# Moving the first pair's low product of a fused attention and RWKV kernel one TensorE stop up

## The chip, the cores and the metric

The kernel runs on 8 cores of one Trainium2 chip, each with its own 4 of the 32 samples; the cores don't talk to each other. The time is device microseconds of the slowest core. All operands are fp32, except those of the matmuls whose result nobody reads.

## What is computed

Two layers, one behind the other. Each sample is 64 tokens of 256 channels.

Layer 0 is a cross attention: `xn = groupnorm(input)`, `q = Wq xn + bq`, `k, v = Wkv context + bkv`, for each of 8 heads `att = softmax(q k)`, `y = att v`, and `input + Wo y + bo`. The 256 columns are the positions, the 64 rows the channels.

Layer 1 is an RWKV block. Its beginning is what the change touches:

```
xa  = ln(x) * ln1_w + ln1_b
sx  = concat(state row, xa[:, :-1]) - xa          # "difference"
xxx = xa + sx * maa_x                             # "sum"
t   = tanh(xxx @ maa_w1)                          # "low product", "low tanh"
m_j = t_j @ maa_w2[j]                             # "mix", j = w, k, v, r, g
x_j = xa + sx * (maa_j + m_j)
```

From these come decay, k, v, r and a gate, then a scan over tokens with a state of 8 x 8 for each of 32 heads, a group norm, a product with `Wo`, and a channel mix (two products, squared relu, sigmoid gate).

## The kernel before

The program is written by hand for each engine; every order and every wait on a semaphore is explicit. An engine's list is first that of `attention`, then that of `rwkv`, with no barrier between them.

The attention works on 16 units (`UNITS`), unit `g` being sample `m = g // 4` and head pair `v = g % 4`. A unit goes through these steps:

- `score(g)` on TensorE (line 713) into two PSUM banks, 0 and 1 for even units, 2 and 3 for odd ones;
- `row_max(g)` on VectorE (line 456);
- `exps(g, h)` on ScalarE (line 588), for both heads `h`, two instructions each;
- `invert_sums(g, h)` on VectorE (line 462, reciprocals);
- `normalise(g, h)` on GpSimd (line 400), two rows each. The very last row is VectorE's (line 552);
- `turn(g)` on TensorE (line 737), transposes into banks 4 and 5;
- `take_pT(g)`, the copy of these out of PSUM: one bank by ScalarE (line 613), the other by VectorE (line 486);
- `attend(g)` on TensorE (line 757), which needs both halves of pT(g).

TensorE's list has 16 stops. Stop `g` is `score(g + 2)`, a product of the table `IN_SLOT` if there is one for `g`, `attend(g - 1)`, `turn(g)`. Such a product is a `qq` (line 683), a `z` of a sample (line 693) or the transpose for the first layer norm (`ln`, line 195). It goes through banks 4 and 5, so it waits until pT(g - 1) is taken, and `turn(g)` waits until it is taken itself. `z(1)` is used from `attend(4)` on. Score(g) waits until all exponentials of unit `g - 2` are done.

The order is different in stop 15: the low product of the first pair of samples (line 249), `turn(15)`, `attend(14)`, `attend(15)`. The low product waits for all exponentials, as it writes banks 2 and 3, and for the two sums.

VectorE's step `g` is `take_pT(g - 1)`, a residual or a layer norm piece in some steps, the copy of the slot's product, `row_max(g + 2)`, the two `invert_sums(g + 1, h)`. In step 13 the two differences `low_differences` (line 215) follow them; in step 14 the two sums `low_sums` (line 238) precede them. Behind step 15 stand the last normalisation and `take_pT(15)`.

ScalarE's step `g` is `take_pT(g - 1)`, `exps(g + 1, 0)`, its copy of the slot's product, `exps(g + 1, 1)`. Behind step 15 are a load of the Tanh table (line 639), `take_pT(15)`, and then the two `low_tanh` of the second layer. TensorE's first work of the second layer is `mix(0)` (line 1295), and the first of VectorE's that depends on the last unit is the last sample's residual behind `attend(15)`.

Of the kernel before, what the change touches and what calls it, by code (L numbers as in the profile page):

```python
# [25 lines left out]
QT = C // P  # L26
UNITS = B * HP
# [215 lines left out]
def low_products(nc, pe, shared, pair, low_banks):  # L243

    maa_w1 = shared.par("maa_w1", CT)
    for bank, cols in zip(low_banks, (slice(0, P), slice(P, P + MD))):
        for ci in range(CT):
            pe.wait_ge(shared.low_input, CT * pair + ci + 1)
            ins = nc.tensor.matmul(bank, maa_w1[:, ci, cols], shared.xx[:, ci, pair * P:(pair + 1) * P],
                                   start=ci == 0, stop=ci == CT - 1)  # L250
        ins.then_inc(shared.low_product, 1)


def attention(nc, sb, sem, shared, dram):
# [29 lines left out]
    qq = sb("qq", [P, B, HP, C])  # L284
    z = sb("z", [P, B, QT, H, CC])
    PROBS = 2
    probs = sb("probs", [P, PROBS, 2, QT, C])
    neg_max = sb("neg_max", [P, 2, 4])
    sums = sb("sums", [P, 2, 4])
    recip = sb("recip", [P, 2, 4])  # L290
# [25 lines left out]
    def row_half(g, r):  # L316
# [29 lines left out]
    probs_ready = sem("probs_ready")  # L346
    recip_ready = sem("recip_ready")
    norm_ready = sem("norm_ready")
    last_norm = sem("last_norm")
# [10 lines left out]
    first_added = sem("first_added")  # L360
    residual_added = sem("residual_added")

    IN_SLOT = {1: ("z", 1), 3: ("qq", 4), 4: ("qq", 5), 5: ("z", 2), 6: ("qq", 6), 7: ("qq", 7), 9: ("z", 3),
               12: ("ln", 0)}

    RESIDUALS = {5: 0, 9: 1}
# [52 lines left out]
    def vector(dve):  # L419
# [34 lines left out]
        def row_max(g):  # L454
            dve.wait_ge(scores_ready, g + 1)
            nc.vector.tensor_reduce(neg_max[:, g % 2, :], both_scores(g), mybir.AxisListType.X, ALU.max, negate=True)\  # L456
                .then_inc(max_ready, 1)

        def invert_sums(g, h):
            s, cols = g % 2, slice(2 * h, 2 * h + 2)  # L460
            dve.wait_ge(probs_ready, 4 * g + 2 * h + 2)
            nc.vector.reciprocal(recip[:, s, cols], sums[:, s, cols]).then_inc(recip_ready, 1)  # L462

        def take(kind, n):
            bank = product_banks(kind, n)
            if kind == "qq":
                p, v = divmod(n, HP)
                dve.wait_ge(qq_full, n + 1)
                nc.vector.tensor_scalar(qq[:, 2 * p + 1, v, :], bank[1][:, 0:C], qq_bias[:, v:v + 1], None, ALU.add)\  # L469
                    .then_inc(qq_by_dve, 1)  # L470
            elif kind == "ln":
                dve.wait_ge(norm1.turned, CT)
                nc.vector.tensor_scalar(norm1.xa[:, 1, PAIR_SAMPLES[0], 1:L + 1], by_sample(bank[1][:, 0:P]),  # L473
                                        shared.par("ln1_w")[:, 1:2], shared.par("ln1_b")[:, 1:2], ALU.mult, ALU.add)\
                    .then_inc(norm1.affine_done, 1)
            else:
                dve.wait_ge(z_full, n + 1)
                nc.vector.tensor_copy(z[:, n, 1, :, :], by_head(bank[1])).then_inc(z_by_dve, 1)

        def take_pT(g):  # L480

            dve.wait_ge(turned_ready, g + 1)
            if g > 1:

                dve.wait_ge(attended, g - 1)
            nc.vector.tensor_copy(row_half(g, 1), blocks(turned[1])).then_inc(pT_by_dve, 1)  # L486

        def add_residual(m, part):

            i, s = divmod(m, 2)  # L490
            rows = HALF[s]
            if part == 0:
                dve.wait_ge(attended, HP * (m + 1))
                nc.vector.scalar_tensor_tensor(X[rows, i, :], acc[s][0:CC], out_bias[rows, 0:1], X[rows, i, :],
                                               ALU.add, ALU.add).then_inc(first_added, 1)
            else:
                dve.wait_ge(first_added, m + 1)
                nc.vector.tensor_tensor(X[rows, i, :], acc[s][CC:P], X[rows, i, :], ALU.add)\
                    .then_inc(residual_added, 1)
# [11 lines left out]
        take("qq", 3)  # L511
        for g in range(UNITS):
            m, v = divmod(g, HP)
            if g > 0:
                take_pT(g - 1)
            if g in RESIDUALS:
                for part in range(2):
                    add_residual(RESIDUALS[g], part)
            if g == UNITS // 2 + 2:

                dve.wait_ge(residual_added, 2)
                norm1.moments(nc, dve, X, 0)
            if g == UNITS // 2 + 3:
                norm1.normalise(nc, dve, X, 0)
            if g in IN_SLOT and IN_SLOT[g][0] != "ln":
                take(*IN_SLOT[g])
            if g + 2 < UNITS:
                row_max(g + 2)
            if g in IN_SLOT and IN_SLOT[g][0] == "ln":
                take(*IN_SLOT[g])  # L530
            if g == UNITS // 2:

                dve.wait_ge(loaded_state, 16)
                nc.vector.tensor_reduce(shared.state_sum[:, :, :], shared.state.rearrange("p c t b -> p c b t"),
                                        mybir.AxisListType.X, ALU.add).then_inc(shared.state_centred, 1)
                dve.wait_ge(shared.state_centred, 1)
                for c in range(CT):
                    sums_of_heads = shared.state_sum[:, c, :].unsqueeze(1).broadcast_to((P, HS, B))
                    nc.vector.scalar_tensor_tensor(shared.a[:, c * HS:(c + 1) * HS, :, 0], sums_of_heads, -1.0 / HS,
                                                   shared.state[:, c, :, :], ALU.mult, ALU.add)\  # L540
                        .then_inc(shared.state_centred, 1)
            if g + 1 < UNITS:
                if g == UNITS - 2:
                    low_sums(nc, dve, shared, 0)
                for h in range(2):
                    invert_sums(g + 1, h)
                if g == UNITS - 3:
                    low_differences(nc, dve, shared, 0)
        n = 2 * QT - 1
        dve.wait_ge(recip_ready, 2 * UNITS)  # L550
        last = probs[:, (UNITS - 1) % PROBS, 1, QT - 1, :]
        nc.vector.tensor_scalar(last, last, recip[:, (UNITS - 1) % 2, n:n + 1], None, ALU.mult).then_inc(last_norm, 1)
        take_pT(UNITS - 1)
        for part in range(2):
            add_residual(B - 2, part)
# [8 lines left out]
    def scalar(act):  # L564
# [62 lines left out]
        for g in range(UNITS):  # L627
# [3 lines left out]
            if 0 < g < UNITS - 1:  # L631
                exps(g + 1, 0)
            if g in IN_SLOT:
                take(*IN_SLOT[g])
            if 0 < g < UNITS - 1:
# [6 lines left out]
    def tensor(pe):  # L642
# [32 lines left out]
        def product(kind, n):  # L675
            bank = product_banks(kind, n)
            if kind == "qq":
                p, v = divmod(n, HP)
                pe.wait_ge(xn_ready, p + 1)
                if n == 0:  # L680
                    pe.wait_ge(wqk_ready, 2)
                for s in range(2):
                    ins = nc.tensor.matmul(bank[s][:, 0:C], wqk[HALF[s], v, :, :], xn[HALF[s], p, :],  # L683
                                           start=True, stop=True)
                ins.then_inc(qq_full, 1)
            elif kind == "ln":
                norm1.turn(nc, pe, bank, ident, [0])
            else:
                if n == 0:
                    for loaded in loaded_cd:  # L690
                        pe.wait_ge(loaded, 16)
                for k in range(QT):
                    ins = nc.tensor.matmul(bank[k][:, :], cd[HALF[k], n, k * P:(k + 1) * P], wz[HALF[k], :, :, :],  # L693
                                           start=True, stop=True)
                ins.then_inc(z_full, 1)
# [91 lines left out]
        for g in range(UNITS):  # L787
            m, v = divmod(g, HP)
            if g + 2 < UNITS:
                score(g + 2)  # L790
            if g in IN_SLOT:

                pe.wait_ge(pT_by_act, g)
                pe.wait_ge(pT_by_dve, g)
                product(*IN_SLOT[g])
            if g == UNITS - 1:

                pe.wait_ge(probs_ready, 4 * UNITS)
                low_products(nc, pe, shared, 0, low_banks_of(shared, 0))
                turn(g)  # L800
                attend(g - 1)
            else:
                if g > 0:
                    attend(g - 1)
                turn(g)
        attend(UNITS - 1)

    return Layer(sync, gpsimd, vector, scalar, tensor)


def low_banks_of(shared, pair):

    first, second = ((2, 3), (7, 6))[pair]
    return shared.banks[first][:, 0:P], shared.banks[second][0:MD, T:T + P]


# [782 lines left out]
```

## Time and profile before

| | us |
|---|---|
| median of 3 runs | 121.03 |
| lowest and highest run | 116.78, 121.27 |
| the profiled execution's own time | 116.79 |
| its span (slowest core) | 114.8 |
| spans of the 8 cores | 114.2 to 114.8 |
| busy: TensorE, VectorE, ScalarE, GpSimd | 103.8, 87.4, 69.4, 45.7 |

The span is from the first to the last instruction of the core; the execution's own time has some 2 us around it. Busy times are for one core and overlap. Times in the rows further down are us from the span's start on that core.

### The profile page before, as it was taken

How to read it: one execution, taken by the hardware profiler on the slowest of the kernel's cores; microseconds unless marked ns; L12 is line 12 of the kernel's file. 1: busy time of each engine (PE TensorE's matmuls, PEld its weight loads, DVE VectorE, ACT ScalarE, POOL GpSimd, SP SyncE). 2: the span in 40 equal slices, each digit the busy share in tenths (PEclk: the TensorE clock that was granted, in tenths of full speed). 3: DMA queues.
4: the chain of work that ended last, by engine and by line, in shares of the span. 5: the costliest groups of instructions: out<-in, count | busy, mean ns of one | idle time of the engine just before them, and what ended most of it. 6: DMA issues, size and time to landing. Idle time of an engine off the chain costs nothing.

```text
span 114.8 us, 2647 instructions; the slowest of 8 cores (114.2 to 114.8 us)
## 1 busy us (share of the span) xinstructions
PE 103.8 (90%) x934; PEld 67.1 (58%) x934; DVE 87.4 (76%) x216; ACT 69.4 (60%) x214; POOL 45.7 (40%) x93
## 2 busy tenths in 40 slices
PE   5999997999999999999887997989999699699990
PEld 2257755666646665666545654766785465344980
DVE  0337685878787789898686689999979999598852
ACT  3016698889988998899797956152152106823830
POOL 0001066283556656388558000023949995000000
PEclk9999999999999999999999999999999999999999
DMA  2991999800000000000000000000000000000002
GB/s 58 238 185 38 230 352 319 314 12 6 0 3 6 0 0 3 6 0 0 9 0 0 0 6 0 0 0 3 0 0 0 0 6 0 0 0 0 0 0 91
DMA packets 1980, 5.40 MB, mean 47 GB/s; under 512 B 432, under 2 KB 1584, under 8 KB 1840
## 3 DMA queue, kind: packets, MB, share of 16 engines
q1 hardware_dynamic: 1680, 4.91, 15.4%
q10 hardware_dynamic: 288, 0.33, 1.1%
q8 instruction: 7, 0.11, 0.4%
q14 instruction: 5, 0.04, 0.1%
HBM read 4.98 MB, written 0.26 MB: 46 GB/s over the span
## 4 chain that ended last, share of the span: by engine, by line
PE 65%; DVE 17%; ACT 8%; issue 4%; DMA 3%; DVEq 0%; ACTq 0%
PE psum L713 13%; PE psum L757 12%; PE psum L737 8%; PE psum L147 5%; PE psum L1380 4%; PE psum L693 3%; DMA X<-x_dram 3%; DVE xj L1002 3%; ACT probs L588 3%; PE psum L683 3%; PE psum L1280 3%; DVE s L1074 3%; PE psum L1465 2%; DVE xj L994 2%; DVE a L1065 2%
## 5 line engine op out<-in xcount | busy, mean ns | idle before, releaser
L400 POOL TENSOR_SCALAR probs<-probs,recip 128x256 f32<-128x256 f32 x63 | 29.2, 482 | 23.6 <-DVE recip L462 23.5
L588 ACT ACTIVATE probs<-psum,neg_max 128x256 f32<-128x256 f32 x64 | 29.9, 482 | 0.0
L456 DVE TENSOR_REDUCE neg_max<-psum 128x4 f32<-128x1024 f32 x16 | 19.5, 1218 | 2.4 <-PE psum L713 2.4
L713 PE MATMUL psum<-cd,qq 64*128 64x256 f32 x128 | 17.9, 395 | 0.7 <-ACT probs L588 0.6
L757 PE MATMUL psum<-pT,z 128*64 128x256 f32 x128 | 17.2, 391 | 1.3 <-DVE pT L486 1.3
L757 PEld LDWEIGHTS psum<-pT,z 128*64 128x64 f32 x128 | 8.2, 136 | 9.3 <-issue 4.8
L588 ACT ACTIVATION_READ_ACCUMULATOR probs<-psum,neg_max 128x1 f32 x64 | 13.6, 212 | 0.0
L737 PEld LDWEIGHTS psum<-ident,probs 64*128 64x128 f32 x256 | 9.5, 138 | 6.6 <-issue 6.1
L147 PE MATMUL psum<-idle 128*128 128x512 bf16 x40 | 12.0, 445 | 1.2 <-DVE idle L420 1.2
L713 PEld LDWEIGHTS psum<-cd,qq 64*128 64x128 f32 x128 | 12.0, 186 | 1.8 <-issue 0.7
L486 DVE COPY pT<-psum 128x512 f32<-128x512 f32 x16 | 10.9, 682 | 2.2 <-PE psum L737 2.1
L737 PE MATMUL psum<-ident,probs 64*128 64x64 f32 x256 | 11.5, 228 | 0.8 <-DVE xa_time L473 0.5
L975 POOL TENSOR_TENSOR rs<-r,s 128x256 f32<-128x256 f32 x15 | 10.8, 734 | 2.9 <-ACT r L1196 2.0
L613 ACT COPY pT<-psum 128x512 f32<-128x512 f32 x16 | 9.4, 589 | 4.1 <-PE psum L737 4.0
L1074 DVE TENSOR_TENSOR_SCAN s<-psum,a 128x256 f32<-128x256 f32 x16 | 10.8, 686 | 0.4
L1380 PE MATMUL psum<-v,params_sb 128*128 128x256 f32 x32 | 9.8, 399 | 0.4 <-DVE a L1065 0.3
L147 PEld LDWEIGHTS psum<-idle 128*128 128x128 bf16 x40 | 4.2, 116 | 5.8 <-issue 2.2
L1380 PEld LDWEIGHTS psum<-v,params_sb 128*128 128x128 f32 x32 | 5.5, 189 | 3.1 <-DVE a L1065 1.6
L469 DVE TENSOR_SCALAR qq<-psum,qq_bias 128x256 f32<-128x256 f32 x8 | 3.7, 480 | 3.9 <-PE psum L683 3.9
L1280 PE MATMUL psum<-xj,params_sb 128*128 128x256 f32 x24 | 6.3, 383 | 0.0
L947 POOL TENSOR_TENSOR xj<-xj,xa_time 128x256 f32<-128x256 f32 x1 | 0.7, 682 | 13.5 <-DVE xj L1002 13.5
L1065 DVE TENSOR_TENSOR a<-psum,k 128x252 f32<-128x252 f32 x12 | 4.9, 407 | 1.1 <-PE psum L1380 1.0
(144 smaller groups left out, 150.8 us busy)
## 6 DMA issues: line engine op xcount, KB each, us to landing
params_sb<-params_dram SPq DMA_DIRECT2D x1, 3408.0 KB, 14.3
cd<-ctx_dram SPq DMA_DIRECT2D x2, 256.0 KB, 6.6
params_sb<-params_dram SPq DMA_DIRECT2D x1, 322.5 KB, 7.0
params_sb<-params_dram ACTq DMA_DIRECT2D x1, 260.0 KB, 5.3
X<-x_dram SPq DMA_DIRECT2D x1, 256.0 KB, 3.9
out_dram<-X SPq DMA_DIRECT2D x2, 128.0 KB, 1.7
params_sb<-params_dram ACTq DMA_DIRECT2D x1, 65.0 KB, 3.6
state_sb<-state_dram SPq DMA_DIRECT2D x1, 32.0 KB, 3.3
```

Source lines behind the costliest of these rows:

```text
L147: nc.tensor.matmul(bank[:, :], self.idle[:, 0:P], self.idle[:, :], start=True, stop=True)
L400: nc.gpsimd.tensor_scalar(row, row, recip[:, s, n:n + 1], 1.0, ALU.mult, ALU.mult)\
L456: nc.vector.tensor_reduce(neg_max[:, g % 2, :], both_scores(g), mybir.AxisListType.X, ALU.max, negate=True)\
L486: nc.vector.tensor_copy(row_half(g, 1), blocks(turned[1])).then_inc(pT_by_dve, 1)
L588: nc.scalar.activation(probs[:, g % PROBS, h, q, :], scores(g, h)[:, q * C:(q + 1) * C], ACT.Exp, bias=neg_max[:, s, n:n + 1], accum_out=s ...
L713: ins = nc.tensor.matmul(scores(g, h)[:, q * C:(q + 1) * C], qq[HALF[h], m, v, q * P:(q + 1) * P], cd[HALF[h], m, :], start=True, stop=True)
L737: ins = nc.tensor.transpose(blocks(turned[r])[:, (h * QT + k) * QT + q, :], probs[rows, g % PROBS, h, q, k * P:(k + 1) * P], ident[rows, r ...
L757: ins = nc.tensor.matmul(acc[m % 2][HALF[h]], z[:, m, k, 2 * v + h, :], pT[:, g % 2, h, k, :], start=v == 0 and k == 0, stop=v == HP - 1 a ...
L975: nc.gpsimd.tensor_tensor(rs[:, n % RING, :], r[:, c, :], s[:, n % RING, :], ALU.mult)\
L1074: nc.vector.tensor_tensor_scan(s[:, n % RING, :], factors.rearrange("p b l -> p (b l)"), a[:, n, :, :].rearrange("p b l -> p (b l)"), 0.0, ...
L1280: ins = nc.tensor.matmul(bank, w[:, ci, cols], src[:, ci, :], start=ci == 0, stop=ci == CT - 1)
L1380: nc.tensor.matmul(spread_bank(n), spread[:, t, :], v1[:, c, :], start=True, stop=True)\
```

## The change

Five edits, in `attention` only:

- `z(1)` is in slot 2 of `IN_SLOT`, not in slot 1;
- the two differences stand at the end of VectorE's step 12, not 13;
- the two sums stand in step 13, not 14, again ahead of that step's `invert_sums`;
- the last normalisation on VectorE stands ahead of `take_pT(14)`, not behind it;
- the first pair's low product stands in TensorE's stop 14, between the place of the slot's product and `attend(13)`. It waits for the exponentials up to unit 14 and writes banks 0 and 1. (ScalarE's `low_tanh` reads them by the same function.)

```diff
-    IN_SLOT = {1: ("z", 1), 3: ("qq", 4), 4: ("qq", 5), 5: ("z", 2), 6: ("qq", 6), 7: ("qq", 7), 9: ("z", 3),
+    IN_SLOT = {2: ("z", 1), 3: ("qq", 4), 4: ("qq", 5), 5: ("z", 2), 6: ("qq", 6), 7: ("qq", 7), 9: ("z", 3),
...
         for g in range(UNITS):
             m, v = divmod(g, HP)
+            if g == UNITS - 1:
+
+                n = 2 * QT - 1
+                dve.wait_ge(recip_ready, 2 * UNITS)
+                last = probs[:, g % PROBS, 1, QT - 1, :]
+                nc.vector.tensor_scalar(last, last, recip[:, g % 2, n:n + 1], None, ALU.mult).then_inc(last_norm, 1)
             if g > 0:
                 take_pT(g - 1)
...
             if g + 1 < UNITS:
-                if g == UNITS - 2:
+                if g == UNITS - 3:
                     low_sums(nc, dve, shared, 0)
                 for h in range(2):
                     invert_sums(g + 1, h)
-                if g == UNITS - 3:
+                if g == UNITS - 4:
                     low_differences(nc, dve, shared, 0)
-        n = 2 * QT - 1
-        dve.wait_ge(recip_ready, 2 * UNITS)
-        last = probs[:, (UNITS - 1) % PROBS, 1, QT - 1, :]
-        nc.vector.tensor_scalar(last, last, recip[:, (UNITS - 1) % 2, n:n + 1], None, ALU.mult).then_inc(last_norm, 1)
         take_pT(UNITS - 1)
...
                 product(*IN_SLOT[g])
+            if g == UNITS - 2:
+
+                pe.wait_ge(probs_ready, 4 * (UNITS - 1))
+                low_products(nc, pe, shared, 0, low_banks_of(shared, 0))
             if g == UNITS - 1:
-
-                pe.wait_ge(probs_ready, 4 * UNITS)
-                low_products(nc, pe, shared, 0, low_banks_of(shared, 0))
                 turn(g)
                 attend(g - 1)
...
-    first, second = ((2, 3), (7, 6))[pair]
+    first, second = ((0, 1), (7, 6))[pair]
```

## Rows read from the trace of the kernel before

**Rows 1.** The page's head and its row of TensorE's granted clock.
```profile
span 114.8 us, 2647 instructions; the slowest of 8 cores (114.2 to 114.8 us)
...
PEclk9999999999999999999999999999999999999999
```

**Rows 2.** Chain of waits, starts of stops 1, 4, 5, 7, 9, 10, 11, 12.
```profile
18.33 1.14 PE psum L713 x8
...
28.01 1.05 PE psum L713 x8
...
31.20 1.05 PE psum L713 x8
...
38.24 1.05 PE psum L713 x8
...
44.14 1.05 PE psum L713 x8
...
47.95 1.14 PE psum L713 x8
...
50.84 0.92 PE psum L713 x7
...
53.45 1.15 PE psum L713 x8
```

**Rows 3.** Timeline of TensorE: start, duration, work, idle before it and its end.
```profile
61.05 1.08 PE L757 MATMUL psum<-pT,z 128*64 128x256 f32 x8 [1.31 <-DVE pT L486]
62.07 0.71 PE L737 MATMUL psum<-ident,probs 64*128 64x64 f32 x16
```

**Rows 4.** Chain of waits from 57 to 67 us.
```profile
57.66 1.96 ACT probs L588 x8
...
62.77 1.19 PE psum L249 x8
...
64.61 1.96 PE psum L757 x16
```

**Rows 5.** Timeline of VectorE from 57 to 64 us.
```profile
57.18 0.69 DVE L486 COPY pT<-psum 128x512 f32<-128x512 f32 x1 [0.60 <-PE psum L737]
...
59.24 0.15 DVE L462 RECIPROCAL recip<-sums 128x2 f32<-128x2 f32 x1
...
59.72 0.58 DVE L215 TENSOR_TENSOR sx_time<-xa_time 128x128 f32<-128x128 f32 x2
60.23 0.68 DVE L486 COPY pT<-psum 128x512 f32<-128x512 f32 x1
60.83 0.82 DVE L238 SCALAR_TENSOR_TENSOR xx<-sx_time,params_sb,xa_time 128x128 f32<-128x128 f32 x2
...
62.24 0.17 DVE L462 RECIPROCAL recip<-sums 128x2 f32<-128x2 f32 x1 [0.52 <-ACT probs L588]
62.82 0.69 DVE L486 COPY pT<-psum 128x512 f32<-128x512 f32 x1 [0.41 <-PE psum L737]
63.43 0.34 DVE L552 TENSOR_SCALAR probs<-probs,recip 128x256 f32<-128x256 f32 x1
```

**Rows 6.** Timeline of ScalarE from 62.8 us on.
```profile
62.82 0.59 ACT L613 COPY pT<-psum 128x512 f32<-128x512 f32 x1 [0.60 <-PE psum L737]
63.42 1.28 ACT L639 ACT_TABLE_LOAD   x1
64.72 0.59 ACT L613 COPY pT<-psum 128x512 f32<-128x512 f32 x1
```

**Rows 7.** Timeline of GpSimd, the rows of units 13 and 14.
```profile
56.34 1.84 POOL L400 TENSOR_SCALAR probs<-probs,recip 128x256 f32<-128x256 f32 x4 [1.30 <-DVE recip L462]
59.49 2.02 POOL L400 TENSOR_SCALAR probs<-probs,recip 128x256 f32<-128x256 f32 x4 [1.31 <-DVE recip L462]
```

**Rows 8.** Timeline of the second pair's sums (VectorE) and low product (TensorE).
```profile
70.68 0.61 DVE L238 SCALAR_TENSOR_TENSOR xx<-sx_time,params_sb,xa_time 128x128 f32<-128x128 f32 x2
71.08 1.31 PE L249 MATMUL psum<-xx,params_sb 128*128 128x128 f32 x8 [0.76 <-DVE xx L238]
```

## The prediction

> **What bounds the kernel now.** I read the page's head first [rows 1]: TensorE is busy for 90% of 114.8 us and its granted clock is in the top tenth in every slice, that is the 2.4 GHz level. So an edit pays only where TensorE waits, or where it moves the end of TensorE's last attention stop. Then the chain of waits through the attention units: from 18.33 to 53.45 us it is TensorE work without a break [rows 2], so there the order of the products shouldn't matter, only their sum. Then the end of the attention. TensorE stands idle for 1.31 us before `attend(13)`, until VectorE's copy of pT(13) [rows 3]: from 59.74 to 61.05. The chain comes to that copy through ScalarE's exponentials of unit 14, 57.66 to 59.62, and afterwards is TensorE's again: the low product at 62.77, both last `attend`s from 64.61 to 66.57 [rows 4]. All that follows (last residual, statistics, the second layer) hangs on that end at 66.57, so what counts is by how much it moves.
>
> What stands beside this chain is as important. VectorE [rows 5] does the differences at 59.72 and so copies pT(13) at 60.23; it does the sums at 60.83, idles, and does the last normalisation at 63.43, after the copy of pT(14). ScalarE [rows 6] copies pT(14) at 62.82, loads the Tanh table from 63.42 to 64.70 and copies pT(15) at 64.72. It is never idle in these three steps, though it looks hidden behind TensorE's turn of unit 15.
>
> **z(1) goes from stop 1 to stop 2.** No instruction is added or removed. Stops 1 to 3 together take 28.01 - 18.33 = 9.68 us now. Afterwards stop 1 is plain, stop 2 has a z product and stop 3 a qq product behind it. Stops 5 and 6 have that very order: 38.24 - 31.20 = 7.04. A plain stop (stop 11) is 53.45 - 50.84 = 2.61 [rows 2]. Sum 9.65; stop 10, which is plain too but behind a z stop, is 50.84 - 47.95 = 2.89, which would make 9.93; stop 9, a z stop that also has the state's sums on VectorE, is 47.95 - 44.14 = 3.81. So the bounds are -0.03 and +0.25. I take +0.05: in stop 3 VectorE now has the z copy and the row maximum ahead of pT(2), on which the qq product waits. ScalarE's and VectorE's z copies move with it, into slots such as they have in stop 5. Behind ScalarE's z copy the second half of `exps(3)` is queued, for which `score(5)` waits; in stop 6 the same wait ends as TensorE gets there. If that cover fails, the +0.25 is the price.
>
> **The differences, one unit up.** Two operations leave the stretch ahead of pT(13). They now stand behind `invert_sums(13)`, whose last reciprocal ends at 56.58; VectorE is then idle for 0.60 us until `turn(12)` ends and it copies pT(12) at 57.18 [rows 5]. The pair took 0.58 us, with GpSimd normalising beside it [rows 5, 7], and the next operation started 0.51 after the first one's start. The slot fits: cost 0, bound +0.1.
>
> **The sums, one unit up.** They now stand behind `row_max(15)`, ahead of both reciprocals of unit 14. The first of these started at 59.24 [rows 5]. The pair took 0.82 beside GpSimd, but 0.61 for the second sample pair where GpSimd was idle, and an operation that waits for nothing starts 0.08 us before the end of the one ahead (60.83 against 60.23 + 0.68 = 60.91) [rows 5, 8]. At 59.24 GpSimd is through unit 13 (56.34 + 1.84 = 58.18) [rows 7] and has nothing until those reciprocals come, so I take 0.61: sums until 59.85, reciprocals from 59.77, pT(13) from 59.90 to 60.59 (before 60.23 to 60.91). GpSimd started 0.25 after the first reciprocal [rows 5, 7]; now 60.02, four rows in 1.84 to 2.02, until 61.9 or 62.0. That is behind the first half of `turn(14)` and in front of the second.
>
> **The low product in stop 14.** Its 1.19 us [rows 4] leave stop 15 and go into the idle gap. In the second pair it ended 1.10 us after the second sum did (72.39 - 71.29) [rows 8]. So it ends at 59.85 + 1.10 = 60.95, or 61.16 with the longer sums, and `attend(13)` starts at 60.9 to 61.1 instead of 61.05. The product thus fills the gap and `turn(14)` moves by -0.15, bounds -0.2 and +0.1. That it writes banks 0 and 1 costs nothing: the exponentials of unit 14 have left them by 59.62 [rows 4], before the first sum is there.
>
> **The last normalisation, ahead of pT(14).** Now at 62.42, when the last reciprocal is done, 0.34 us [rows 5], and pT(14) was due at 62.82. Cost 0 in its old place; with `turn(14)` 0.15 earlier it delays VectorE's copy of pT(14) by 0.1. GpSimd's rows of unit 15 now run beside it and it may wait for one, a price of up to 0.2 by the difference of 0.82 and 0.61 us in the sums.
>
> **Stop 15 without the product.** `turn(14)` ends at 62.78 - 0.15 = 62.63, VectorE's pT(14) at 63.40 and TensorE starts `turn(15)` some 0.14 later (61.05 after 60.91), at 63.55 instead of 63.96: of 1.19 us removed 0.41 are left, because the copy that lay beside the product is now the wait. `attend(14)` is then over at 63.55 + 0.71 + 1.0 = 65.27. But `attend(15)` also waits for ScalarE's half of pT(15), and that comes behind the table load. `turn(14)` at 62.63 gives a copy from 62.67 to 63.26, the load until 64.55, the copy of pT(15) until 65.16, and TensorE at 65.30. It ends at 66.35 against 66.57: -0.2. Here the table load takes over as what ends last; an earlier `turn(15)` can't help. The whole late part is worth -0.2, bounds -0.4 (nothing on ScalarE binding) and +0.3 (long sums, contention at each step).
>
> ACT_TABLE_LOAD is 1.28 us here and the next copy starts 0.02 after it [rows 6]. The Trainium skill (ScalarE: Activation LUTs, section What ACT_TABLE_LOAD costs) adds a DRAIN of some 1.38 us to each switch, 2.66 in all; by that `attend(15)` would end near 67.7, but the trace doesn't agree, as the row shows no such gap.
>
> **Sum.** +0.05 - 0.2 = -0.15 us. The profiled execution took 116.79 us around its span of 114.8; it becomes 116.65, a ratio of 0.999. The runs shown have a median of 121.03 between 116.78 and 121.27, so the profiled one stands 3.5% under the median and the same program gives either end. Carried to the median, 121.03 x 0.999 = 120.9. The range must hold both ends of the unchanged program: 116.78 less 0.5, and 121.27 plus 0.3, so 116.3 to 121.6. Against 116.79 alone my range is 116.3 to 117.2.
>
> **Rivals.**
> Rival A, slower: the differences and GpSimd collide in unit 12. GpSimd normalises unit 13 from 56.34 to 58.18 [rows 7], just where the differences now stand. If they don't fit the 0.60 us before pT(12), `attend(12)` has hardly any slack: the copy ends at 57.87 [rows 5], and `score(15)`, 1.05 us by the other stops [rows 2], ends near 58.1 as `turn(12)` ended just ahead of 57.18. From 0.1 us over the slot on, every further tenth moves `turn(13)`, `turn(14)` and the end. The sums show contention of 0.21 us for a pair [rows 5, 8]. If one or each of the two waited for a whole GpSimd row (1.84 / 4 = 0.46) on top of the pair's 0.58, they would run over the slot by 0.44 or 0.90; less the 0.1 of slack and the 0.15 of my sum the end comes 0.2 or 0.65 later, 117.0 to 117.4 in place of 116.79. Against it: the pair's 0.58 was taken beside GpSimd already. The Trainium skill (SBUF — State Buffer, section Who interferes with whom) states this as a lock: a VectorE instruction with two SBUF inputs and a GpSimd one that reads SBUF exclude each other, and the later waits in full. By that rule the slot could be missed; the rows agree in kind, not yet in that size. Chance 0.15.
> Rival B, faster: the table load doesn't bind, or TensorE gains the product's full time. 1.19 us off gives 115.6; 0.4 to 0.5 more than my sum is what the rows of ScalarE leave open. For it: a whole product goes into idle time. Against it: the 0.69 us copy and the back-to-back ScalarE rows. Chance 0.10.
> Rival C: the product doesn't get into the gap, since the sums come late and push GpSimd's rows and `turn(14)`: same place as now, +0.1 to +0.4, 117.0. Chance 0.10.
> The forecast has 0.60. The last 0.05 are for what no row shows.
>
> A measurement of this kernel tells about 2% from no change; that is 2.3 us, twice what the whole product costs and far more than any idle time touched. So within 2%: 0.92, faster 0.04, slower 0.04.
>
> **What the changed profile would show.** Low product from about 59.8 to 61.0, and TensorE's 1.31 us wait gone; a new wait of about 0.9 us ahead of `turn(15)` on VectorE's pT(14); the Tanh table load still back to back between the two ScalarE copies and `attend(15)` released by the second; its end at 66.2 to 66.5; `sx_time` at 56.5 and pT(12) still at 57.2; sums of 0.61. Wrong would be: pT(12) later than 57.3, `turn(14)` waiting for GpSimd, `attend(15)` released by TensorE alone, or a new gap in stops 1 to 3.

## The result and the profile after

The change makes the kernel 0.8% slower: over 10 runs of each, taken in turns on one chip, the ratio is **1.0081, 95% [1.0061, 1.0102]**, some +0.9 us. The medians are 117.69 us for the changed kernel (117.17 to 122.18) and 116.78 for the one before (116.47 to 121.27). My forecast was -0.15 us. In a part of the runs of either kernel a core is 3 to 5 us longer at random; the ratio leaves these runs out, and every mean of core spans below leaves out such cores (spans under 115.6 us count).

**The schedule.** The profiled execution of the changed kernel took 117.17 us. Most rows below are from core 1, which is in its first instructions 0.3 us behind the core of [rows 1 to 8]; I therefore compare distances from the start of stop 1's score. First the chain of waits (start, duration, work), which gives the stops, to be held against [rows 2, 4]:

```profile
18.65 1.13 PE psum L715 x8
...
21.44 0.92 PE psum L715 x8
...
25.15 1.13 PE psum L715 x8
...
28.49 1.04 PE psum L715 x8
...
53.92 1.15 PE psum L715 x8
...
64.82 2.04 PE psum L759 x16
```

Stops 1 to 3 take 28.49 - 18.65 = 9.84 us, before 9.68 [rows 2]. The attention runs from 18.65 to 66.86, 48.21 us; before it was 66.57 - 18.33 = 48.24 [rows 2, 4]. On all eight cores it is 48.08 to 48.23 now and 48.22 to 48.24 before. So the two parts of the change cancel. Then the timeline of all engines from 56.9 us on (start, duration, engine, line, operation, idle time before it and what ended it), to be held against [rows 3, 5, 6, 7]:

```profile
56.95 0.67 DVE L215 TENSOR_TENSOR sx_time<-xa_time 128x128 f32<-128x128 f32 x2
...
57.64 0.69 DVE L486 COPY pT<-psum 128x512 f32<-128x512 f32 x1
58.62 1.08 PE L759 MATMUL psum<-pT,z 128*64 128x256 f32 x8
59.64 0.71 PE L739 MATMUL psum<-ident,probs 64*128 64x64 f32 x16
59.70 0.61 DVE L238 SCALAR_TENSOR_TENSOR xx<-sx_time,params_sb,xa_time 128x128 f32<-128x128 f32 x2
...
60.28 1.27 PE L249 MATMUL psum<-xx,params_sb 128*128 128x128 f32 x8
...
60.39 0.69 DVE L486 COPY pT<-psum 128x512 f32<-128x512 f32 x1
60.47 3.27 POOL L400 TENSOR_SCALAR probs<-probs,recip 128x256 f32<-128x256 f32 x7 [1.68 <-DVE recip L462]
61.48 1.08 PE L759 MATMUL psum<-pT,z 128*64 128x256 f32 x8
62.49 0.71 PE L739 MATMUL psum<-ident,probs 64*128 64x64 f32 x16
63.05 0.35 DVE L519 TENSOR_SCALAR probs<-probs,recip 128x256 f32<-128x256 f32 x1
63.24 0.59 ACT L615 COPY pT<-psum 128x512 f32<-128x512 f32 x1 [0.43 <-PE psum L739]
63.31 0.68 DVE L486 COPY pT<-psum 128x512 f32<-128x512 f32 x1
63.84 1.28 ACT L641 ACT_TABLE_LOAD   x1
64.10 0.71 PE L739 MATMUL psum<-ident,probs 64*128 64x64 f32 x16 [0.90 <-DVE pT L486]
...
65.14 0.59 ACT L615 COPY pT<-psum 128x512 f32<-128x512 f32 x1
...
66.79 0.73 PE L1298 MATMUL psum<-low,params_sb 32*128 32x128 f32 x16
```

Here nearly all is as the forecast drew it: the differences fit ahead of pT(12), the sums take 0.61, the low product stands in the gap before `attend(13)`, a new wait of 0.90 stands before `turn(15)`, the table load lies back to back between ScalarE's copies.

**Outside the schedule.** The time that the kernel lost is in no slice of any engine. Over the 10 runs, the execution's time less the longest of its eight spans (I call it the tail) has a median of 2.80 us, 2.10 to 3.29. In the profiled execution of before it was 116.79 - 114.8 = 1.99, and over 29 runs taken at another time the median was 1.84. The page of after is that of core 7, which it names as the slowest, though the row of spans gives core 1 the longest span:

```profile
span 114.3 us, 2647 instructions; the slowest of 8 cores (114.1 to 115.0 us)
```

```profile
core 1: 115.0 us, clock 1.000
...
core 7: 114.3 us, clock 0.997
```

What that core 7 does behind its last instruction is in the view of DMA transfers for 114.4 to 118 us (40 slices of 0.09 us; a packet is put where it starts):

```profile
core 7 of [0, 1, 2, 3, 4, 5, 6, 7], span 114.3 us
DMA  0000000000000000009000000000000000000000
...
q8 instruction: 1, 0.02, 2.3%
```

It is one 16 KB packet of the queue that brings instructions. It starts in the nineteenth slice, from 114.4 + 18 x 0.09 = 116.02 us on, and lasts 2.3% of 16 engines x 3.6 us = 1.3 us, so it ends at 117.3 to 117.4; the execution's time is 117.17. No other core of that execution has a packet behind its span. The same view of core 1 of the kernel before:

```profile
core 1 of [0, 1, 2, 3, 4, 5, 6, 7], span 114.2 us
DMA  0000000090000000000000000000000000000000
...
q8 instruction: 1, 0.02, 2.3%
```

There it starts in the ninth slice, 115.12 to 115.21 us, and is over at 116.5, ahead of that execution's 116.79. Cores 4 and 5 of that execution have such a packet too, the other five have none.

### The profile page after: what moved, and what is told of

Read it like the earlier page. It is cut to its first block, busy times and chain, and to the rows that moved or that the text cites. A ratio compares the mean times of both kernels' runs of the same rounds, so it can differ in the third digit from the quotient of the medians.

```text
span 114.3 us, 2647 instructions; the slowest of 8 cores (114.1 to 115.0 us)
## 1 busy us (share of the span) xinstructions
PE 103.2 (90%) x934; PEld 66.5 (58%) x934; DVE 87.2 (76%) x216; ACT 69.2 (61%) x214; POOL 45.6 (40%) x93
## 4 chain that ended last, share of the span: by engine, by line
PE 65%; DVE 17%; ACT 8%; issue 4%; DMA 3%; DVEq 0%; ACTq 0%
PE psum L715 14%; PE psum L759 12%; PE psum L739 8%; PE psum L147 5%; PE psum L695 4%; PE psum L1383 4%; DMA X<-x_dram 3%; DVE xj L1005 3%; ACT probs L590 3%; PE psum L685 3%; PE psum L1283 3%; DVE s L1077 3%; PE psum L1468 2%; DVE xj L997 2%; DVE a L1068 2%
## 5 line engine op out<-in xcount | busy, mean ns | idle before, releaser
L147 PE MATMUL psum<-idle 128*128 128x512 bf16 x40 | 11.4, 428 | 1.2 <-DVE idle L420 1.2
```

What stands on the lines that cost most here:

```text
L147: nc.tensor.matmul(bank[:, :], self.idle[:, 0:P], self.idle[:, :], start=True, stop=True)
```

## The experiments

15 kernels ran, each in 5 rounds beside the kernel before on the same chip. The table has for each the ratio to before, the mean span of the undisturbed cores, the same of the kernel before on the same chip at the same time, the median tail of all runs, and in how many runs the tail was over 2.2 us; in brackets stands the same for the runs that the ratio uses, as a longer core can hide a late packet of another. Of 116 runs of the kernel before beside them 2 were over (1 of 61; medians 1.83 to 1.86), and of the 10 of the changed kernel above 8 (7 of 8).

| run | ratio, 95% | mean span | before's | tail | over 2.2 |
|---|---|---|---|---|---|
| b1_before_again | 1.0028 [0.9947, 1.0109] | 114.29 | 114.35 | 1.90 | 0 of 12 (0 of 4) |
| b2_after_again | 1.0060 [1.0020, 1.0099] | 114.33 | 114.35 | 2.64 | 10 of 12 (8 of 10) |
| b3_z_only | none | 114.55 | 114.35 | 1.82 | 0 of 6 (0 of 1) |
| b4_late_only | 1.0023 [0.9986, 1.0059] | 114.07 | 114.35 | 2.03 | 4 of 12 (4 of 7) |
| c1_vector_only | 0.9944 [0.9898, 0.9989] | 114.10 | 114.36 | 1.82 | 0 of 12 (0 of 6) |
| c2_table_behind | 1.0063 [1.0015, 1.0111] | 114.53 | 114.36 | 1.94 | 4 of 12 (3 of 9) |
| c3_eight_fewer | 1.0365 [1.0307, 1.0422] | - | 114.36 | 2.06 | 2 of 6 (2 of 6) |
| c4_waits_at_end | 0.9999 [0.9954, 1.0043] | 114.60 | 114.36 | 1.86 | 0 of 12 (0 of 7) |
| d1_before_waits | 1.0040 [0.9992, 1.0089] | 114.66 | 114.33 | 1.78 | 0 of 12 (0 of 6) |
| d2_vector_waits | 1.0014 [0.9951, 1.0076] | 114.34 | 114.33 | 1.80 | 0 of 15 (0 of 7) |
| d3_late_waits | 1.0001 [0.9954, 1.0048] | 114.29 | 114.33 | 1.86 | 0 of 12 (0 of 5) |
| d4_late_waits_table | 1.0056 [0.9982, 1.0129] | 114.51 | 114.33 | 1.82 | 0 of 12 (0 of 4) |
| e1_tensor_only | 1.0209 [1.0161, 1.0256] | 115.78 | 114.28 | 1.86 | 0 of 6 (0 of 5) |
| e2_late_six_waits | 0.9998 [0.9975, 1.0021] | 114.20 | 114.28 | 1.82 | 0 of 12 (0 of 10) |
| e3_vector_again | 0.9974 [0.9962, 0.9987] | 114.00 | 114.28 | 1.84 | 0 of 12 (0 of 11) |

(e1's spans are all longer; its mean is that of the spans below 117 us.)

**Both kernels again** (no edit).

> The kernel before, unchanged, as a control. Theory 1 (the slowdown of 0.9 us lies around the instructions and belongs to the new program, since the spans of the profiled executions and the attention's 48.2 us are the same): ratio 1.000 within 0.003, and the time of a run stands 2.0 to 2.3 us over its longest core span, where the changed kernel's stands 2.1 to 3.3 over it. Theory 2 (the 0.9 us is drift between the stretches of time in which the two kernels were measured): this control scatters as far as the changed kernel does, 117.2 to 118.0 us in some runs, with the same 2.1 to 3.3 us around its spans.

> The changed kernel again. Theory 1: ratio 1.006 to 1.010 to the kernel before on the same chip, longest spans 114.3 to 115.0. Theory 2: the ratio comes out anywhere from 0.998 to 1.010 and differs from the first measurement's 1.008 by more than its interval.

Measured: the kernel before against itself is not told apart from 1, the changed one is slower again, by 0.6%. Its mean span is 0.02 us from that of before, its tail 0.8 longer (2.64 against 1.84). So the loss is real, and nearly all of it is the tail. Core 1 of this run shows the late packet too, in the same stretch; it starts in the slice from 114.4 + 21 x 0.09 = 116.29 to 116.38 and lasts 1.2 us, and the time was 117.29. It is again the only packet behind a span, and the page is again that of the core that has it, not that of the longest core:

```profile
span 114.2 us, 2647 instructions; the slowest of 8 cores (114.0 to 114.8 us)
```

```profile
core 1 of [0, 1, 2, 3, 4, 5, 6, 7], span 114.2 us
DMA  0000000000000000000008000000000000000000
...
q8 instruction: 1, 0.02, 2.0%
```

**The change in two halves.** b3 is the kernel before with z(1) in slot 2 (first diff, against before); b4 is the changed kernel with z(1) back in slot 1 (second diff, against after).

```diff
-    IN_SLOT = {1: ("z", 1), 3: ("qq", 4),
+    IN_SLOT = {2: ("z", 1), 3: ("qq", 4),
```

```diff
-    IN_SLOT = {2: ("z", 1), 3: ("qq", 4),
+    IN_SLOT = {1: ("z", 1), 3: ("qq", 4),
```

> Only z(1) moved from stop 1 to stop 2. On the schedule: stops 1 to 3 take 9.84 us instead of 9.68 (as in the changed kernel) and the attention ends 0.15 later than before, 48.38 us behind the start of stop 1. Theory 1: on top of that some 0.9 us or nothing, depending on whether this edit carries the part outside the spans; ratio 1.001 or 1.008. Theory 2: ratio 1.001.

> All of the change except z(1)'s move, which stays in stop 1. On the schedule: the attention ends 0.05 to 0.15 us earlier than before, 48.1 behind the start of stop 1, as the loss of 0.15 us in stops 1 to 3 is gone. Theory 1: ratio 0.999 or 1.007, by whether this part carries what is outside the spans. Theory 2: ratio 0.999.

Measured: b3's attention takes 48.38 us, +0.16, and its mean span is +0.20. It has no ratio (one undisturbed run, 116.8 us, with a tail of 1.8). Six cores of its profiled execution have a packet behind the end, all starting 0.9 to 1.2 us behind it. b4's attention takes 47.9 to 48.06 us, -0.2 to -0.3, and its mean span is 0.28 shorter. So the late part does what I forecast and a little more, and the move of z(1) takes it back. But b4 isn't faster by its time: in 4 of the 7 runs that the ratio uses the tail was 2.5 to 3.1 us, and in its profiled execution three cores have a packet that starts 1.8 to 2.3 us behind their end. Core 0 of b4, timeline of TensorE:

```profile
59.64 1.27 PE L249 MATMUL psum<-xx,params_sb 128*128 128x128 f32 x8
60.84 1.08 PE L759 MATMUL psum<-pT,z 128*64 128x256 f32 x8
...
64.10 2.13 PE L759 MATMUL psum<-pT,z 128*64 128x256 f32 x16
```

From the start of `attend(13)` to the end of the attention it is 66.23 - 60.84 = 5.39 us; before it was 66.57 - 61.05 = 5.52 [rows 3, 4]. A product of 1.19 us has left this stretch, and 0.13 are gained.

**VectorE's order alone.** The differences, the sums and the last normalisation stand as in the changed kernel; the low product stays in stop 15 with banks 2 and 3, and z(1) in slot 1 (c1 and, a second time, e3; against before).

```diff
+            if g == UNITS - 1:
+
+                n = 2 * QT - 1
+                dve.wait_ge(recip_ready, 2 * UNITS)
+                last = probs[:, g % PROBS, 1, QT - 1, :]
+                nc.vector.tensor_scalar(last, last, recip[:, g % 2, n:n + 1], None, ALU.mult).then_inc(last_norm, 1)
             if g > 0:
                 take_pT(g - 1)
...
-                if g == UNITS - 2:
+                if g == UNITS - 3:
                     low_sums(nc, dve, shared, 0)
...
-                if g == UNITS - 3:
+                if g == UNITS - 4:
                     low_differences(nc, dve, shared, 0)
-        n = 2 * QT - 1
-        dve.wait_ge(recip_ready, 2 * UNITS)
-        last = probs[:, (UNITS - 1) % PROBS, 1, QT - 1, :]
-        nc.vector.tensor_scalar(last, last, recip[:, (UNITS - 1) % 2, n:n + 1], None, ALU.mult).then_inc(last_norm, 1)
         take_pT(UNITS - 1)
```

> Only VectorE's part of the change: differences, sums and last normalisation one place up. z(1) stays in stop 1 and the low product in stop 15, banks 2 and 3. Theory F (the time outside the spans comes from TensorE's instruction stream: a 16 KB packet of the instruction queue that some core still fetches behind its last instruction, 1.8 to 2.2 us behind it in the changed kernel, 1.0 to 1.2 in the kernel before): TensorE's stream is that of before, so a run's time stands 1.8 to 2.1 us over its longest span. Theory V (it comes with VectorE's order): 2.1 to 3.3 over it, as in the changed kernel. Schedule, both: attend(13) no longer waits for the differences and starts 0.3 us earlier, and so does all up to the attention's end, 47.9 to 48.0 us behind the start of stop 1 instead of 48.22.

> VectorE's part alone, again. Mean core span 114.10 (before 114.35), time over the longest span 1.75 to 2.1, ratio 0.997 to 0.998. If the first result was luck: 1.000.

Measured: 0.9944 and again 0.9974 [0.9962, 0.9987]: faster than both kernels, spans 0.26 and 0.28 shorter, no tail over 2.2 us. Timeline of TensorE, core 0 of c1:

```profile
60.29 1.08 PE L759 MATMUL psum<-pT,z 128*64 128x256 f32 x8 [0.88 <-DVE pT L486]
61.94 1.27 PE L249 MATMUL psum<-xx,params_sb 128*128 128x128 f32 x8
63.80 2.03 PE L759 MATMUL psum<-pT,z 128*64 128x256 f32 x16
```

The wait before `attend(13)` is 0.88 in place of 1.31 [rows 3], as the copy of pT(13) isn't behind the differences any more. From there to the end it is 65.83 - 60.29 = 5.54 us, the length of before. The attention takes 47.95. So the whole gain of the late part is to be had from VectorE's order, and moving the product in TensorE's list adds nothing to it: in c1 `attend(13)` starts 47.95 - 5.54 = 42.41 us behind stop 1 and 5.54 follow, in b4 42.51 to 42.67 and 5.39 follow. The three edits on VectorE did not run one by one; that it is the differences' move, and not that of the sums or of the last normalisation, is read from this wait alone.

**The product's move alone** (against before).

```diff
-            if g == UNITS - 1:
+            if g == UNITS - 2:
 
-                pe.wait_ge(probs_ready, 4 * UNITS)
+                pe.wait_ge(probs_ready, 4 * (UNITS - 1))
                 low_products(nc, pe, shared, 0, low_banks_of(shared, 0))
+            if g == UNITS - 1:
...
-    first, second = ((2, 3), (7, 6))[pair]
+    first, second = ((0, 1), (7, 6))[pair]
```

> TensorE's part alone: low product in stop 14 and banks 0 and 1, VectorE's order and z(1) as before. Schedule: the sums come at 61.65 as before, the product ends 1.1 us behind them and attend(13) behind that, 1.7 us later than before; the attention ends 1.6 to 1.7 us later, spans 115.9 to 116.1. If TensorE's order alone brings the late packet: time over the longest span 1.9 to 3.3, median over 2.1. If it needs both parts, or a certain timing of TensorE's idle time: 1.75 to 2.0.

Measured: +1.5 us in the attention (49.7), as TensorE now stands in its order before a product whose sums VectorE does late. Core 0, timeline of TensorE:

```profile
60.88 1.44 PE L249 MATMUL psum<-xx,params_sb 128*128 128x128 f32 x8 [1.42 <-DVE xx L238]
62.25 1.08 PE L757 MATMUL psum<-pT,z 128*64 128x256 f32 x8
65.50 2.12 PE L757 MATMUL psum<-pT,z 128*64 128x256 f32 x16
```

Here lies the price of the moved product if its cover fails. The tail stays at 1.86, and no core of the profiled execution has a packet behind its end: the product's new place alone doesn't bring the late packet, though these spans end later and the packets fall elsewhere, so it isn't a clean test.

**The table load behind the last copy.** In c2 ScalarE's copy of pT(15) comes first; d4 is the same upon b4, with the waits told of below (the diff is against after).

```diff
-        act.preload_act_table(ACT.Tanh)
         take_pT(UNITS - 1)
+        act.preload_act_table(ACT.Tanh)
```

> The changed kernel with the Tanh table loaded behind ScalarE's copy of pT(15), not ahead of it. If the table load binds the end of the attention (my forecast): attend(15) follows attend(14) at once, and the attention ends 0.1 us earlier, 48.12 instead of 48.22 behind the start of stop 1. If it doesn't bind: no difference there. The low tanh comes 1.3 us later, 66.9 instead of 65.6, still before mix(0) is missed by VectorE at 68.5, though mix(0) may now wait for it by 0.3. Time over the longest span as in the changed kernel, 2.1 to 3.3, under theory F as under V.

> As d3, and the Tanh table loaded behind the copy of pT(15). If the load binds the end of the attention: 0.1 us off again, attention ends 47.85 to 47.95, ratio 0.997. If VectorE's copy of pT(14) and turn(15) bind: no difference from d3.

Measured: c2's attention takes 48.08 to 48.14 us over its cores. Where `attend(12)` comes late (39.96 us or more behind stop 1) that is 48.11 to 48.14 in place of 48.19 to 48.23, so there the load was what ended last, with 0.1 us. On the other cores it is 48.08 to 48.10, as in the changed kernel: there the load did not bind. The spans are 0.2 longer all the same, in c2 (114.53 against 114.33 of after) and in d4 (114.51 against 114.29 of d3). Core 0 of c2, timeline:

```profile
64.42 2.03 PE L759 MATMUL psum<-pT,z 128*64 128x256 f32 x16
64.53 0.59 ACT L615 COPY pT<-psum 128x512 f32<-128x512 f32 x1 [1.11 <-PE psum L739]
...
65.13 1.28 ACT L642 ACT_TABLE_LOAD   x1
...
66.42 0.42 ACT L1182 ACTIVATE low<-psum 128x128 f32<-128x128 f32 x2
...
66.90 0.73 PE L1298 MATMUL psum<-low,params_sb 32*128 32x128 f32 x16 [0.45 <-ACT low L1182]
```

The load now holds back the low tanh, and TensorE's `mix(0)` waits 0.45 us for it, where in the changed kernel it follows the last `attend` at once (66.79, above). The 1.28 us of the load stand in front of one or of the other.

**Other places for the instruction packets.** If the tail is a fetch of instructions, its place should move with their number. c3 takes four of the matmuls that keep TensorE's clock up out of the start of the program, with their weight loads (nobody reads their result, no arithmetic is changed; against after).

```diff
-        shared.keep_clock(nc, turned[1], 10)
+        shared.keep_clock(nc, turned[1], 6)
```

c4 (upon the changed kernel), d1 (upon before), d2 (c1), d3 (b4) and d4 have 24 waits behind TensorE's last matmul, e2 (upon b4) has six, `names[:6]`:

```diff
+        for name in names[:24]:
+            pe.wait_ge(S[name], 1)
```

> The changed kernel with 6 instead of 10 matmuls in the very first stretch that keeps the clock, so 8 instructions of TensorE fewer ahead of everything; the arithmetic is the same. Theory F: the packets of the instruction queue fall elsewhere in TensorE's stream; the time over the longest span changes to 1.8 to 2.1 on most runs, or at least its distribution is another. Theory V: unchanged, median 2.6 to 2.8. Spans unchanged if the clock is still granted by 5.7 us.

Measured: inconclusive on the tail (1.77 to 3.06), but 3.6% slower. On three cores TensorE's granted clock falls in the beginning to the half, which is the 1.2 GHz level. It is the page's row for core 1:

```profile
PEclk9985599999999999999999999999999999999998
```

The slowest core, 7, has a row of nines there, and yet its matmuls of the same stretch take nearly twice as long (first core 1 of after, then core 7 of c3, timeline):

```profile
9.89 1.57 PE L685 MATMUL psum<-xn,wqk 64*128 64x256 f32 x12
...
11.29 2.93 PE L685 MATMUL psum<-xn,wqk 64*128 64x256 f32 x12
```

On core 1 of c3 they take 2.93 too. So these matmuls ran slow on either core, and the row of the clock shows it on one of them alone.

> The changed kernel with 24 waits that are long satisfied behind TensorE's last matmul, where it idles for some 3 us: 23 or 24 instructions more at the end of its stream and nothing ahead of it moved. Theory F: if only the end of the stream matters, the last packet is needed earlier or is another one, and the time over the longest span falls to about 1.9 us or grows beyond 3; if the phase of the packets in the middle decides, no change. Theory V: no change, median 2.6 to 2.8.

> The kernel before with the same 24 satisfied waits behind TensorE's last matmul. If the packets of the instruction queue are the cause: the kernel before had its late packet 1.0 us behind the last instruction, early enough to be hidden in the 1.85 us that stand around every span, so nothing is to be won: ratio 1.000 within 0.003, time over the longest span 1.75 to 1.95. If the waits speed up any kernel for another reason: 0.992 as they did for the changed one.

> VectorE's part alone with the 24 waits. Attention ends 47.95 us behind the start of stop 1 (before 48.22), time over the longest span 1.75 to 1.95: ratio 0.9975, that is 0.3 us faster than before, whatever the theory of the late packet; it is the candidate that beats both kernels.

> The whole change but z(1), with the 24 waits. If the packet is the cause the time over the longest span falls from 2.0 (1.75 to 3.14) to 1.75 to 1.95; attention ends 47.9 to 48.06 behind the start of stop 1: ratio 0.998. If z(1)'s move had a part in it: as b4, 1.002.

> The whole change but z(1), with 6 satisfied waits behind TensorE's last matmul in place of 24. If the waits cost by number: mean core span 114.07 + 0.08 = 114.15 (0.3 us for 24). If 6 are enough for the packet: time over the longest span 1.75 to 2.0 and ratio 0.998; if it takes more: 2.0 and up to 3.1 as b4, ratio 1.002.

All of these waits are satisfied when TensorE gets to them; nothing depends on them. Measured: with them no tail of 75 runs (39 of which the ratios use) is over 2.2 us (medians 1.78 to 1.86), whatever the kernel. The packet then comes while the program still runs: on all eight cores of each of the six profiled executions a packet starts near the end of the program and lands inside the span, and none is left behind it. Core 0 of c4, view of DMA transfers from 109 to 118 us (slices of 0.225 us; the rest in the row is the output):

```profile
DMA  0000000020003920294000000000000000000000
GB/s 0 0 0 0 0 0 0 0 73 0 0 0 137 364 68 14 77 373 132 0 0 0 0 0 0 0 0 0 0 0 0 0 0 0 0 0 0 0 0 0
```

The 73 in the ninth slice is the packet: it starts at 110.8 us, where c4 ends at 114.0. This is what ties the tail to TensorE's instructions being fetched: the only thing changed is how many of them there are at the end. But the kernels with waits have longer spans: 24 of them 114.60 against 114.33 upon after, 0.33 upon before (d1), 0.28 upon c1 (d2: +0.01 in place of -0.26 or -0.28) and 0.24 upon b4 (d3: -0.04 in place of -0.28); six of them 0.20 (e2: -0.08 in place of -0.28). Whether the waits themselves cost this or the fetch that now falls into the span isn't told apart. None of the kernels with waits beats e3, and d2, expected at 0.9975, came to 1.0014. c4 stands at 0.9999 against 1.0060 and 1.0081 without them, so of the 0.7 to 0.9 us lost the waits give the tail back, and the longer span takes a part of it.

## Why the prediction was wrong

The forecast had the sum at -0.15 us and its range against the profiled execution up to +0.4; it is +0.7 to +0.9. The failure is in three steps, and the largest is one that I didn't write down as a step.

- **"The sum is made against its own time": the failed step.** I added a change of the end of the attention to 116.79 as if what lies around the span were fixed. It isn't: the median tail went from 1.84 to 2.64 and 2.80 us, which is +0.8 to +0.96, and that is the whole of the result, as the mean span moved by -0.02. No rival had it; 0.05 were left for "what no row shows". The page of the kernel before did show an instruction queue among its DMA queues. The forecast also took 2% as the least that a measurement of this kernel tells; the interval of the ratio is 0.2% to either side.
- **z(1), +0.05 forecast, +0.16 measured.** The term was mis-sized: I took stop 11 (2.61) as the price of a plain stop. Stop 1 without z takes 21.44 - 18.65 = 2.79, and before's own plain stop 2, 24.82 - 22.02 = 2.80, was the near one (chain of waits of before, below). With it and stops 5 and 6 it is 7.04 + 2.80 = 9.84, just what was measured, +0.16. My upper bound of +0.25 held.

```profile
22.02 1.13 PE psum L713 x8
...
24.82 0.95 PE psum L713 x8
```

- **The late part, -0.2 forecast, -0.28 measured** (b4's mean span; -0.2 to -0.3 in its attention). Most of the rows came as forecast: sums 0.61, the product in the gap, 0.90 of wait before `turn(15)`, the table load with ScalarE's copy 0.02 us behind it. That the load ends last held by 0.1 us on the cores with a late `attend(12)` and not on the others (c2); the forecast had the two paths 0.03 apart (65.27 and 65.30). In the changed kernel itself it came to less. There pT(12) begins 57.64 - 18.65 = 38.99 us behind stop 1, before 57.18 - 18.33 = 38.85 [rows 2, 5], which is z(1)'s 0.16 less a little. And `attend(12)` starts at one of two distances, 0.14 to 0.16 apart, by core: 39.66 or 39.81 before (three cores late), 39.82 or 39.98 now (six cores late, the one shown among them: 58.62 - 18.65 = 39.97). Before, the later one was hidden, as `attend(13)` waited for pT(13) in any case; now TensorE goes from `attend(12)` over `turn(13)` to the low product without a wait, and the 0.15 reach the end of `turn(14)`. I took the gap as idle time and didn't ask what ran up to it.
- **That the product's move carries the gain** was implied and is wrong. I wrote that "of 1.19 us removed 0.41 are left"; c1 shows that with the product still in stop 15 the attention ends as early. The differences' move, which I had priced at 0, carries the gain by the rows of c1, as it frees pT(13).
- **Rival A** (GpSimd beside the differences): the pair took 0.67 where it had taken 0.58, both times beside GpSimd, and it fitted. Alone, in the second pair of samples, it takes 0.49 (timeline of before, below), so GpSimd costs it 0.09 to 0.18. The four GpSimd rows beside it took 1.99 in place of 1.84 [rows 7]. By the Trainium skill (SBUF — State Buffer, section Who interferes with whom) the two lock each other out for whole instructions. In size these rows don't agree: the pair lay wholly within the four rows and both sides together lost 0.33 us at most, where one of them would have had to stand still for the 0.49 of the other. **Rival B** is refuted with c2: taking the load away from the path gave 0.1 at most, not 0.4. **Rival C**: the product was in the gap on all cores.

```profile
70.27 0.49 DVE L215 TENSOR_TENSOR sx_time<-xa_time 128x128 f32<-128x128 f32 x2
```

- The Trainium skill (ScalarE: Activation LUTs, section What ACT_TABLE_LOAD costs) adds a DRAIN to the load. The trace of after doesn't agree either: load from 63.84 to 65.12, copy at 65.14.

**What stays open.** That a fetch of instructions makes the long tails is shown by two things: in the two profiled executions with such a tail the one core with a late packet is the one named as slowest, and the waits take the tail away. What of the fetch the time waits for is open, as in both the packet ends 0.2 us behind the time that was counted. Why it starts 1 us later is open too. In the profiled executions of the kernels without the whole late part (before, b1, b3, c1, e3) all 16 packets behind an end start 0.9 to 1.2 us behind it; where the whole late part stands without waits (after, b2, b4, c2, c3) 7 of 9 start 1.8 to 2.3 behind. So neither z(1)'s move, nor VectorE's order, nor the product's move brings it alone. By the runs that the ratios use, the late part does in 4 of 7, the late part with z(1) moved in 15 of 18, and with the table load moved as well in 3 of 9. What sets it beyond that, these runs don't tell.

## What to carry to other kernels

Where a change is worth a few tenths of a microsecond, split the result first into the cores' spans and what lies behind them: an edit that leaves the spans as they are can still move the time by 0.7%, as here with a fetch of instructions behind the last one. Before moving a product into a gap of the busiest engine, ask what made the gap: here it was one copy on VectorE held back by two small operations, and moving these up on VectorE, with nothing moved on TensorE, gave all of the gain that was seen (0.9974). Take the price of a stop from its nearest neighbour of the same kind, as plain stops here cost from 2.61 to 2.89 us.

## What the chip showed that I had not expected

- A 16 KB packet of the instruction queue can be under way behind a core's last instruction, and when it is late the execution's time is longer: it started 0.9 to 1.0 us behind the end in the kernel before and 1.7 to 2.2 behind in the changed one, and took 0.9 to 1.3 us.
- With 24 waits that are already satisfied behind TensorE's last matmul the span is 0.24 to 0.33 us longer, with six 0.20; so the price isn't in proportion to their number. The fetch that falls into the span with them may be a part of it.
- Six in place of ten clock-keeping matmuls in one place at the start cost 3.6% of the time. The granted clock fell to its 1.2 GHz level on three of eight cores; others had matmuls as slow (2.93 in place of 1.57 us) under a granted clock that shows no fall.
- Of small VectorE operations a pair that takes 0.49 alone took 0.58 and 0.67 beside a busy GpSimd, and one that takes 0.61 alone took 0.82; the last normalisation took 0.35 beside GpSimd and 0.34 before.
